# Moving three copies of transposed exponentials to ScalarE and leaving one idle matmul of five, in a cross-attention and mixture-of-experts kernel

**Trace summary.** The page is one execution under the profiler, slowest core; times in us unless marked ns, Lnnn a source line. Parts: engine busy times, 40 slices in busy tenths (PEclk is TensorE's granted clock), DMA queues, the critical chain, the costliest instruction groups (busy, mean ns, idle before and its releaser), DMA issues.

```text
span 185.2 us, 4389 instructions
## 1 busy us (share of the span) xinstructions
PE 156.6 (85%) x1716; PEld 115.2 (62%) x1716; DVE 135.9 (73%) x360; ACT 92.0 (50%) x159; POOL 64.5 (35%) x86
## 2 busy tenths in 40 slices
PE   0399877899888875299798999999999999999981
PEld 0276755688777765286285866574666666666661
DVE  0639989999999969934984899759995555556661
ACT  2464656876766884559404455495124222222220
POOL 8200066667586886722322355445000000000000
PEclk9999999999999999555589999999999999999997
DMA  6960140032320120000120000000001000000002
GB/s 161 332 274 4 38 107 0 5 92 60 117 71 4 57 62 0 2 4 0 57 57 4 0 0 2 5 0 0 0 0 28 32 0 0 4 0 0 2 0 57
DMA packets 5380, 7.57 MB, mean 41 GB/s; under 512 B 2960, under 2 KB 3216, under 8 KB 5104
## 3 DMA queue, kind: packets, MB, share of 16 engines
q1 hardware_dynamic: 4672, 6.22, 11.1%
q10 hardware_dynamic: 688, 1.07, 2.2%
HBM read 5.61 MB, written 1.05 MB: 36 GB/s over the span
## 4 chain that ended last, share of the span: by engine, by line
PE 47%; DVE 32%; issue 7%; DMA 6%; ACT 5%; ACTq 1%; DVEq 0%
PE ps L1133 15%; PE ps L1110 6%; PE ps L1109 6%; PE ps L1111 6%; DVE mx L607 5%; DVE Sm L608 3%; PE ps L1122 3%; PE ps L925 3%; DMA wat<-wattn 3%; DMA CT<-od 2%; DVE VF L786 2%; DVE QF L786 2%; PE ps L995 2%; DVE KF L786 2%; PE ps L931 1%
## 5 line engine op out<-in xcount | busy, mean ns | idle before, releaser
L543 ACT ACTIVATE sg<-ps,winv 128x512 f32<-128x512 f32 x34 | 23.4, 687 | 47.0 <-PE ps L1111 46.9
L1133 PEld LDWEIGHTS ps<-eds,hw 128*128 128x128 f32 x272 | 35.9, 195 | 8.6 <-DVE hw L896 2.9
L1133 PE MATMUL ps<-eds,hw 128*128 128x128 f32 x272 | 37.2, 280 | 1.5 <-DVE hw L896 1.0
L888 DVE SCALAR_TENSOR_TENSOR h<-ps,winv,sg 128x512 f32<-128x512 f32 x32 | 24.0, 749 | 17.4 <-ACT sg L543 17.1
L1110 PE MATMUL ps<-xl,wh 128*128 128x512 f16 x68 | 26.8, 394 | 0.0
L1111 PE MATMUL ps<-xh,wl 128*128 128x512 f16 x68 | 26.8, 394 | 0.0
L1109 PE MATMUL ps<-xh,wh 128*128 128x512 f16 x68 | 26.7, 393 | 0.0
L896 DVE TENSOR_TENSOR hw<-h,ps 128x512 f32<-128x512 f32 x32 | 21.9, 684 | 2.5 <-PE ps L1122 1.8
L412 POOL TENSOR_TENSOR Pl<-P,Ph 128x616 f16<-128x616 f32 x16 | 21.7, 1356 | 1.3
L397 POOL TENSOR_TENSOR egu<-egu,wfac 128x256 f32<-128x256 f32 x17 | 10.5, 615 | 30.3 <-ACT wh L435 30.0
L429 ACT ACTIVATE P<-Sm,bias,escale 128x616 f32<-128x616 f32 x16 | 14.4, 900 | 3.9 <-DVE Sm L608 3.6
(11 more groups left out here) (139 smaller groups left out, 267.9 us busy)
## 6 DMA issues: line engine op xcount, KB each, us to landing
egu<-eg SPq DMA_DIRECT2D x1, 1088.0 KB, 7.4
egu<-eu SPq DMA_DIRECT2D x1, 1088.0 KB, 9.4
eds<-ed SPq DMA_DIRECT2D x3, 256.0 KB, 2.6
x_sb<-x SPq DMA_DIRECT2D x4, 128.0 KB, 5.2
od<-On SPq DMA_DIRECT2D x2, 256.0 KB, 2.0
CT<-od SPq DMA_DIRECT2D x2, 256.0 KB
KZ<-KF SPq DMA_DIRECT2D x6, 77.0 KB, 2.2
sel<-csel SPq DMA_DIRECT2D x1, 384.0 KB, 5.2
```

Source lines behind the costliest of these rows:

```text
L543: nc.scalar.activation(sg[:, n % 2], ps[:, n % 2, :], ACT.Silu, scale=winv[:, 0:1]).then_inc(silu_ready, 1)
L888: i = nc.vector.scalar_tensor_tensor(out=up_dst[:, m % 2], in0=ps[:, 2 + m % 2, :], scalar=winv[:, 1:2], in1=sg[:, m % 2], op0=ALU.mult, o ...
L1133: last = mm(ps[:, 6, P * r:P * (r + 1)], hw[:, n % 2, P * r:P * (r + 1)], eds[:, at], start=(at == 0 and r == 0), stop=(at == UNITS - 1 an ...
```

**Timings so far.**

| what | before |
|---|---|
| device time, median of 3 runs | 186.4 us (185.32 to 188.07) |
| the profiled execution | 186.98 us, its span 185.2 us |
| busy: TensorE, VectorE, ScalarE, GpSimd | 156.6, 135.9, 92.0, 64.5 us |
| copy of a turned half, 77x512 f32, on ScalarE / VectorE | 0.58 / 0.68 us |
| starts of the maximum of successive steps | 35.94, 38.73, 42.05, 45.38, 48.12, 50.79 us |
| 44 to 50 us: TensorE and VectorE busy | 5.58 and 5.86 of 6.00 us |
| granted clock of TensorE | 1.00 to 73.6 us, 0.50 to 94.2 us, 1.00 behind it |

**Computes.**

```python
q, k, v = layernorm(x) @ wq.T, ctx @ wk.T, ctx @ wv.T      # 16 heads of 8, by reshape
scores = where(mask, -inf, q @ k.T / sqrt(8))
x = x + (softmax(scores) @ v) @ wproj.T
h = layernorm(x)
s = sigmoid(h @ gate_w.T)                                  # 32 experts in 4 groups
w = top8(s + bias, inside the best 2 groups); w = 2.5 * s[w] / sum(s[w])
x = x + sum_e w_e * down_e(silu(gate_e h) * up_e h) + shared(h)
```

**Change tried.** The low half's copy is ScalarE's in all 16 steps (`LOW_ACT` is the first step in which it is), behind its copy of the high half. One idle matmul stands in front of the routing turn of the first half instead of five. Nothing that is computed changes.

```diff
-        LOW_ACT = 3
-        WAIT_FOR_W3 = 5
+        LOW_ACT = 0
+        WAIT_FOR_W3 = 1
```

**Estimate beforehand.** VectorE and TensorE were nearly full in the early attention loop, TensorE becoming the bound during query pieces and bounding the expert stage. 186.4 - 1.0 - 0.8 = 184.6, taken as 184.8 us for handovers; range 183.0 to 187.2.

**Outcome.** The kernel now needs 0.58% less time.

| what | before | after |
|---|---|---|
| device time, median of 20 runs | 186.25 us | 184.41 us |
| ratio after / before, 95% interval | | 0.9942 (0.9916 to 0.9968) |
| span of the profiled execution | 185.2 us | 182.2 us |
| busy: VectorE, ScalarE | 135.9, 92.0 us | 133.6, 93.6 us |

The medians are of all 20 runs; the ratio is of the fast runs alone, which leaves out those more than 1.5% above the fastest of their kernel (seven of before, two of after), so that it stands for less than the 1.8 us between the medians. That is 1.1 us less, 0.6 to 1.6 us by its interval. The two profiled executions differ by 3.0 us, more than that, so their difference has to be taken apart before any of it is put down to the change.

A forecast was written before the change was run, and what follows sets the result against it.

The forecast's parts named there:

- handovers: Whole kernel: allowance for handovers, by which the summed 184.6 us was taken as 184.8 us.
- the two forecast terms: Attention loop about 1.0 us shorter by moved copies; routing turn 0.8 us earlier with one idle matmul.
- VectorE's relief of 2.03 us: Attention loop, steps 0 to 3: of 2.03 us taken from VectorE about 1.0 arrives, TensorE bounding during query pieces.
- its high half, will wait about 0.4 us behind the second copy: Attention loop, ScalarE: with 2.75 us of work a step, the next high half waits about 0.4 us.
- With one idle matmul the turn is 0.8 us earlier, and this stays: Routing turn: follows the weights by about 0.1 us, 0.8 us earlier; kept because TensorE bounds the expert stage.
- The clock had risen ahead of the idle matmuls, so it holds: Before the routing turn: clock rose from 0.5 to 1.0 at about 94.2, expected to hold over a one-microsecond gap.
- loss of some 10 us: Expert stage, counter-case: clock at 0.5 for a stretch as long as 20 us, giving 195 us; slower overall got 0.07.

The follow-up runs named there:

- a second comparison: The changed kernel (low copies on ScalarE, one idle matmul) measured again against the kernel before, beside the copies-only kernel on one chip: ratio 0.9882, median 184.09 us.
- the copies alone: Only the three low copies moved to ScalarE, five idle matmuls kept, against the kernel before; run twice: ratio 0.9891, then 0.9879 (median 184.60 us).

**Why the prediction was right in its sum, and where its terms were off.**

The main cause of the measured gain is the shorter attention loop: with three copies of 0.68 us taken from VectorE it became 0.84 us shorter. The routing turn, which follows the routing weights at once with one idle matmul in front of it, adds a part, and so does a shorter normalising stretch, whose cause was not isolated. The loop, between the row maximum of step 3 and the division of step 7, took 25.28 us in the three traces in which VectorE made the low copies of steps 0 to 2, and 24.43 to 24.45 us in the four in which ScalarE made them: 0.84 us, the same with one idle matmul or five. From the written routing weights to the matmul that spreads them over the experts there were 1.94 us before and 1.39 us after: 0.55 us. This second amount is that of one pair of traces: with one idle matmul the distance was 1.16 to 1.39 us in three traces, with five 1.23 to 3.18 us in four. Everything behind that, 84.07 us, is equal to a hundredth in all eight traces, and TensorE is busy there (80.72 of 82.00 us from 98 to 180 us before); so both amounts reach the end. Together they make 1.4 us. The change was measured at a ratio of 0.9942 (0.9916 to 0.9968), 0.6 to 1.6 us, and in a second comparison at 0.9882 (0.983 to 0.9933), 1.3 to 3.2 us. 1.8 us had been forecast, less a little for handovers. That the total fitted is in part luck: the two forecast terms were about 0.4 us too large together, and a third, unforeseen one went the same way.

Point by point:

- *VectorE's relief of 2.03 us arrives as about 1.0 us, because TensorE becomes the bound while it projects query pieces.* Right in mechanism and nearly in size, 0.84 us. TensorE was busy 5.97 and 5.98 of 6.00 us in the windows from 38 to 50, its pieces came every 2.96 us, and VectorE waited 0.36 us for the first half of a piece. The step behind the three copies, still with a piece, even became longer, 2.97 instead of 2.74 us; that loss of 0.23 us was not in the forecast. With VectorE copying in steps 3 to 5 too, the other way round, a copy cost 0.59 us in the loop, double the 0.28 us of a copy in steps 0 to 2: the price of the same 0.68 us instruction depends on how much slack the second engine leaves.
- *ScalarE's next operation on a query piece, its high half, will wait about 0.4 us behind the second copy.* Wrong and without effect. The high half of step 2 began 0.07 us behind the end of the projection (40.99 + 1.08 to 42.14); before, 0.06 us (41.24 + 1.08 to 42.38). The exponential between the second copy and it had just ended (41.12 + 0.91 is 42.03), so ScalarE was in time, with no idle time left there.
- *With one idle matmul the turn is 0.8 us earlier, and this stays.* The turn did follow the weights at once: the gap fell from 0.88 to 0.05 us. The term was still too large, because only the gap was counted: the transpositions of the turn then ran at half clock (0.66 instead of 0.39 us), and 0.28 us went back between the turn and the spreading matmul. That leaves 0.55 us. With the idle matmuls alone reduced the kernel measured 0.9972 (0.9935 to 1.0008), 0.5 us less; with nine of them the gap grew by 1.42 us and the kernel by 1.3 us.
- *The clock had risen ahead of the idle matmuls, so it holds.* The reading was of one execution. In the changed kernel the clock was at 0.5 at that point and rose at 94.8 us, during a stretch with TensorE busy 0.36 of a microsecond. What the step was needed for held: in all four traces with one or nine idle matmuls the clock was back at 1.00 before the spreading matmul, the 84.07 us behind it were not lengthened, and the loss of some 10 us that was feared if the clock stayed at half did not come.
- *Not foreseen: how much the stretch between the loop and the turn varies.* The two profiled executions differ by 3.0 us. Of that 0.24 us lie ahead of the loop, 0.85 in the loop, 0.12 in the transfers, 0.83 in the gap, 0.28 are given back in the turn, and 1.21 us lie in normalising and routing, whose instructions are the same in both. That stretch took 25.5 to 26.9 us over the eight traces, and it was longest (26.92 us) in the one with 20.5 us at half clock and shortest (25.49 us) in one with 10.2 us; between those it doesn't follow the clock strictly (26.11 us in another with 10.2). Not all of it is scatter. Its first part, normalising, took 13.17 to 13.55 us in the three traces in which VectorE made the low copies of steps 0 to 2 alone, and 12.59 to 12.94 us in the five with another number of them, none or six: about 0.6 us less, 0.88 in the pair of before and after. VectorE interleaves it with attention steps of the second half, and the copies may shift the one against the other; that this is the cause was not tested. The rest, routing, took 12.7 to 13.5 us without such an order.

What stays open: the copies alone were measured at 0.9891 (0.981 to 0.9971) and 0.9879 (0.9834 to 0.9925), some 2.0 and 2.3 us and at least 1.4 us by the second interval, against 0.84 us that their loop shows and about 1.4 us with the shorter normalising. For both parts the same sum is about 2.0 us, above the first interval (0.6 to 1.6 us) and inside the second (1.3 to 3.2 us), so the times don't confirm the third piece. What is left is of the size of the scatter of routing, of the transfers (7.6 to 8.3 us) and of the gap, which with five idle matmuls was 0.17, 0.88, 0.93 and 2.12 us in four traces. Whether the earlier loop end makes a good course of the clock more likely, or whether so few executions only happened to have one, was not tried.

**What to carry to other kernels.**

Before pricing work that is taken off the busiest engine, read the busy time of the second one in the same window: here TensorE's 0.17 us of idle in 6.00 was the sign that three copies of 0.68 us could not bring 2.03 us; in the loop they brought 0.84. A filler in front of a wait is to end before the wait does, at the lower clock as well; and its removal is priced up to the next instruction that all wait for, not only to the end of the gap. When two profiles differ by more than the timed runs, cut both at the same instructions, and ask of every piece whether the change touches it, and whether it is equal in the kernels that should not differ there.

**What the runs showed of the hardware.**

TensorE's clock between 73 and 96 us took five different courses in the eight traces, and not one for each kernel: three different kernels had the same one (6.8 us at half, 6.8 at full, 6.8 at half), and the changed kernel and the copies alone had two each. It fell to half (1.2 GHz) between 73.0 and 75.6 us, where TensorE stood idle while VectorE normalised (from 73 to 75 us before, it was busy 0.00 of 2.00 us), and then came back after 6.8 us, after 17 us or after 20.5 us, in most cases to fall once more. Two pages with the same copies, the copies alone first and again second:

```profile
PEclk9999999999999999579579999999999999999998
```

```profile
PEclk9999999999999999755599999999999999999997
```

In the first of them the ten idle passes took 3.72 us and the gap became 2.12 us, the longest with five idle matmuls; in the second they took 2.76 us.

```profile
92.19 3.72 PE L931 MATMUL ps<-ctx_sb,wat 128*128 128x308 f32 x10
```

The Trainium skill, page "TensorE: Matmul & The Clock Gate", section "HAM oscillation — how this bites in real kernels", describes such falls as the result of waits, there for a DMA, that leave TensorE idle; the traces agree in that each first fall came inside a stretch of 3.7 to 4.8 us in which TensorE stood idle.

A small VectorE operation can last as long as the GpSimd pass beside it. In the trace of before the same step on four numbers a row took 0.16 us alone and 1.20 us beside a GpSimd pass:

```profile
73.97 0.16 DVE L589 SCALAR_TENSOR_TENSOR lny<-lnt,lny 128x4 f32<-128x4 f32 x1
...
75.29 1.35 POOL L412 TENSOR_TENSOR Pl<-P,Ph 128x616 f16<-128x616 f32 x1
...
75.46 1.20 DVE L589 SCALAR_TENSOR_TENSOR lny<-lnt,lny 128x4 f32<-128x4 f32 x1
```

It ended at 76.66, just as GpSimd's pass did (76.64). In each of the eight traces one such operation took 1.20 us, though not the same one in all kernels. The Trainium skill, page "SBUF — State Buffer", section "SBUF: two separate sides", says that a VectorE operation with two inputs in SBUF and a GpSimd operation that reads SBUF take turns on a shared pair of ports for a whole instruction; the trace agrees, 1.20 us against 0.16.
